# A two-layer graph network on one core: fewer completion signals from the matrix engine in the edge loop

## The chip, the core and the metric

The kernel runs on one core of a Trainium2 chip. The core has a matrix engine (TensorE, PE in the profile, with its weight loads as PEld), a vector engine (VectorE, DVE), a scalar engine (ScalarE, ACT), a general engine that here issues gathers (GpSimd, POOL), and an engine that only issues transfers (SyncE, SP; its transfers run on 16 DMA engines). Each engine works through its own program in order; engines wait for one another on semaphores, counters that an instruction raises when it is done (`.then_inc`) and that another instruction waits for (`wait_ge`). The metric is the device time of one execution in microseconds (us).

## What is computed

A node table `x` (6250 nodes, 128 columns) and 200000 edges, sorted by their target node, go through two layers.

```python
h = relu(layernorm(x))
# layer 0: attention over the edges, 4 heads of 32
xp = (h @ W).reshape(n, 4, 32)
e  = leaky_relu(a_s[src] + a_d[dst]);  e = exp(e - segment_max(e, dst)[dst])
alpha = e / segment_sum(e, dst)[dst]
x = x + relu(segment_sum(alpha * xp[src], dst) + bias)
# layer 1: edge attributes, then neighbours
h = relu(layernorm(x))
edge_agg = segment_sum(edge_attr @ We + be, dst)
x_comb   = concat([h, edge_agg])
neigh    = segment_sum(x_comb[src], dst)
out = x + relu((x_comb + neigh) @ W1 + b1) @ W2 + b2
```

## The kernel before, in words

The edges are cut into 87 groups of 2304 (`NG` groups, 18 columns `J` of 128 edges each). The groups are handled one after another by an `item` function on each engine; the engines' items overlap only through the order in which each is written. Because the edges are sorted by target, a group touches one window of at most 128 target nodes.

For group n the engines do this, in this order:

- GpSimd gathers the 2304 source rows of group n + 2 into `V[b]` (two buffers), in 18 indirect transfers of 128 rows (`gather`, L892). It may overwrite `V[b]` when the products of group n that read it are done, and waits for that on `vm_b`, in three portions of 6 columns (`QUART`, `QN` = 3).
- SyncE loads the edge attributes of group n + 2 into `AT[b]` (`load_attributes`, L528, waits on `am_b`) and behind it the running sums of window n (`load_sums`, L577), and stores results, among them the adjacency block of group n - 1 (`store_adjacency`, L604, 1176 KB).
- TensorE turns running maxima over partitions (a transposition `thruP` L1267, signal `thruT_b`; a transposition `tailT` L1272, signal `tailT_b`; a product `cback` L1275, signal `cback_b`), sums the peaks of the window (`mg`, L1293, signal `mg_b`), looks each edge's target values up (`lk`, L1309, signal `look`), sums the edge attributes (`attribute_sums`, L1262, signal `am_b`), and sums the weighted gathered rows, the V products (L1326, three portions, each with a signal on `vm_b`). Before the last portion it projects the finished rows of window n - 1 (`project_window`, signal `ym_f`, awaited by VectorE in `finish_projection`).
- Between these steps TensorE also builds the group's part of a bf16 adjacency table, in 18 chunks of 128 edges (`adjacency`, L1232 and L1234). Each chunk lands in one of three PSUM banks, raises `ab_mm`, and ScalarE copies it to SBUF (`keep_adjacency`, written as L928, `xsb<-pt` or `xsb<-pa`, raising `ab_ev`). Chunk c may be computed when chunk c - 3 is copied (chunk 17 when chunk 15 is). Chunks 0 to 2 follow `mg`, 3 to 5 the lookup, 6 to 8 the attribute sums, 9 to 14 the V products, and 15 to 17 come in the next item, behind `cback`.
- VectorE makes the marks from which the chunks are computed (`edge_marks`), scans the maxima (`tails`, L1804, which waits for `thru_c` and `tailT_b`; then L1813, which waits for `cback_b`), updates the peaks (L1845, the first to wait for `mg_b`), finishes the rows of the last window, and weights V.

The start of an item is thus a chain over three engines: V products, chunks 9 to 14 (PE and ACT in turn), the thru transposition, its copy by ACT, the tail transposition, the tails scan on DVE, `cback` on PE, chunks 15 to 17, `mg` on PE, peaks on DVE, lookup, attribute sums, V products of the next group.

45 of the groups (from group 39 on) also carry a job: 7 to 28 products (`job`, L1253) that use what is stored of the second layer; the first of them waits until chunk 14 is copied. Groups 2 to 31, 46 to 51 and 58 to 81 run in loops over pairs of groups, the others are written out one by one (`SPANS`).

## Time and profile before

| | us |
|---|---|
| median of three timed runs (4109.96 to 4118.82) | 4118.80 |
| the profiled execution, its own time | 4097.19 |
| its span, first to last instruction | 4095.30 |
| POOL busy | 1512.0 |
| DVE busy | 1790.0 |
| ACT busy | 1105.5 |
| PE busy (matmuls) | 2054.2 |

The page gives for each engine the time in which its instructions ran, the share of the span, and in its fifth part the groups of instructions with the idle time of the engine just ahead of them and what ended most of it. No engine is busy for more than half of the span. An idle time put down to "remote" ended by a semaphore whose raising instruction had ended longer before; "issue" is idle time that no semaphore ended just then. The timeline gives start, length, engine, line and operation, and in brackets the idle time ahead of an instruction and what ended it.

### The profile page before, as it was taken

To read this page: it belongs to the slowest core of one execution; us is meant where nothing else is said; L and a number is where in the kernel's file an instruction comes from. 1 tells how busy PE (TensorE), PEld (TensorE's weight loads), DVE (VectorE), ACT (ScalarE), POOL (GpSimd) and SP (SyncE) were. 2 spreads that over 40 slices of the span, in tenths; PEclk is the share of its full clock that TensorE was granted. 3 is DMA by queue.
4 is the path that set the end of the run, shared out by engine and by line. 5 is a ranking of instruction groups with operands and counts; after the bars stand their busy time and mean duration, and the time that the engine had idled before them with its cause. 6 is when DMAs were issued, how large, how long until landed. Compare 5 with 4: busy or idle time off the path is not lost.

```text
span 4095.3 us, 61604 instructions
## 1 busy us (share of the span) xinstructions
PE 2054.2 (50%) x16302; PEld 1573.1 (38%) x16302; DVE 1790.0 (44%) x6265; ACT 1105.5 (27%) x2343; POOL 1512.0 (37%) x1625
## 2 busy tenths in 40 slices
PE   4334343434444445465544545544544554455788
PEld 4233232323333334343433434333433343344666
DVE  5444353534444445454543444433443444345222
ACT  3222232323232323232322323222322222233100
POOL 3544434343434343534343343343344334333000
PEclk8667676666666666666777777777777777776899
DMA  9434343343434343444443353443443344333665
GB/s 188 108 103 131 102 128 105 111 121 106 126 104 130 99 139 119 131 135 133 131 136 113 116 161 117 150 128 116 121 152 121 114 132 143 118 119 112 220 193 170
DMA packets 395179, 532.46 MB, mean 130 GB/s; under 512 B 115603, under 2 KB 346723, under 8 KB 383665
## 3 DMA queue, kind: packets, MB, share of 16 engines
q1 hardware_dynamic: 344939, 415.35, 32.7%
q0 software_dynamic: 50112, 115.56, 10.8%
q8 instruction: 61, 1.00, 0.1%
q14 instruction: 67, 0.55, 0.0%
HBM read 385.48 MB, written 145.24 MB: 130 GB/s over the span
## 4 chain that ended last, share of the span: by engine, by line
another core or an unknown queue 33%; PE 25%; issue 17%; DVE 11%; ACT 5%; DMA 4%; ACTq 4%; SPq 1%; DVEq 0%
PE pv L1262 8%; ACT xsb L928 4%; PE pt L1253 4%; ACTq L995 3%; DMA state<-zpart 2%; PE pv L1326 2%; PE pt L1232 2%; PE pv L1383 2%; DVE tabb L1614 1%; PE pa L1309 1%; PE pa L1232 1%; PE pt L1383 1%; DVE big L1898 1%; PE pm L1272 1%
## 5 line engine op out<-in xcount | busy, mean ns | idle before, releaser
L892 POOL DMA_INDIRECT big<-table,idx x1566 | 1485.0, 948 | 2208.1 <-PE pv L1326 1721.2
L928 ACT ACTIVATE xsb<-pt 128x343 f32 x1042 | 482.4, 463 | 1967.4 <-remote 1103.0
L1804 DVE TENSOR_TENSOR_SCAN tails<-thruT,pm 4x128 f32<-4x128 f32 x87 | 35.6, 409 | 1840.5 <-PE pm L1272 1468.6
L1232 PE MATMUL pt<-tabb 128*128 128x343 bf16 x1042 | 387.6, 372 | 816.1 <-issue 631.6
L1232 PEld LDWEIGHTS pt<-tabb 128*128 128x128 bf16 x1042 | 107.6, 103 | 929.1 <-issue 709.9
L1262 PE MATMUL pv<-big 128*128 128x128 f32 x3132 | 448.2, 303 | 7.1 <-ACT big L928 7.0
L1262 PEld LDWEIGHTS pv<-big 128*128 128x128 f32 x3132 | 415.7, 214 | 29.4 <-ACT big L928 10.1
L1326 PE MATMUL pv<-big 128*128 128x133 f32 x3132 | 390.7, 279 | 0.0
L1326 PEld LDWEIGHTS pv<-big 128*128 128x128 f32 x3132 | 368.0, 190 | 4.3
L928 ACT ACTIVATE xsb<-pa 128x343 f32 x521 | 241.3, 463 | 463.2 <-remote 328.7
L1614 DVE TENSOR_TENSOR tabb<-pc,keyp 128x2064 bf16<-128x2064 bf16 x261 | 319.6, 1224 | 0.0
L1253 PE MATMUL pt<-tabb,pro 128*128 128x384 bf16 x315 | 109.7, 524 | 340.1 <-ACT xsb L928 258.0
L1232 PE MATMUL pa<-tabb 128*128 128x343 bf16 x521 | 194.9, 374 | 166.7 <-issue 115.9
L1898 DVE TENSOR_TENSOR big<-big,pm 128x768 f32<-128x768 f32 x261 | 233.5, 950 | 27.8 <-ACT pm L928 27.8
L1272 PE MATMUL pm<-ident,pre 128*4 128x128 f32 x87 | 32.2, 370 | 388.5 <-ACT thruT L928 267.3
L1234 PE MATMUL pt<-tabb 128*128 128x49 bf16 x1041 | 224.1, 215 | 0.0
L1253 PEld LDWEIGHTS pt<-tabb,pro 128*128 128x128 bf16 x315 | 43.1, 151 | 390.4 <-ACT xsb L928 253.3
L928 ACT ACTIVATE big<-selb 128x2304 f32<-128x2304 bf16 x87 | 184.0, 2115 | 1.0 <-issue 1.0
L1272 PEld LDWEIGHTS pm<-ident,pre 128*4 128x4 f32 x87 | 9.1, 105 | 407.7 <-issue 407.5
L1232 PEld LDWEIGHTS pa<-tabb 128*128 128x128 bf16 x521 | 58.4, 112 | 230.6 <-issue 138.9
L1614 DVE TENSOR_TENSOR tabb<-pc,lop 128x768 bf16<-128x768 bf16 x261 | 144.3, 553 | 3.2
L1614 DVE TENSOR_TENSOR selb<-pc,drp 128x2304 bf16<-128x2304 bf16 x87 | 116.2, 1336 | 0.0
(336 smaller groups left out, 3285.4 us busy)
## 6 DMA issues: line engine op xcount, KB each, us to landing
adj<-xsb SPq DMA_DIRECT2D x87, 1176.0 KB
big<-in_edge_attr_dram SPq DMA_DIRECT2D x87, 1152.0 KB
selb<-rel SPq DMA_DIRECT2D x87, 576.0 KB
pro<-adj SPq DMA_DIRECT2D x28, 896.0 KB
big<-table,idx POOLq DMA_INDIRECT x1566
state<-sums SPq DMA_DIRECT2D x87, 130.5 KB
sums<-state SPq DMA_DIRECT2D x87, 130.5 KB
pro<-adj SPq DMA_DIRECT2D x12, 672.0 KB
```

The costliest lines, as they stand in the source:

```text
L892: pool.indirect_dma_start(out=V[b][:, j, 0:rows], out_offset=None, in_=table, in_offset=bass.IndirectOffsetOnAxis(ap=index[b][:, j:j + 1], ...
L928: return nc.scalar.activation(out_, in_, func, **kw).then_inc(s(name), 1)
L995: _, at = nc.values_load_multi_w_load_instructions(offs[0:1, bass.DynSlice(n * OW + lo, hi - lo)], engines=[mybir.EngineType.Activation], ...
L1232: ins = nc.tensor.matmul(to, ohl[:, c, :], ohk[:, c, 0:KW], start=True, stop=alone)
L1234: ins = nc.tensor.matmul(to.rearrange("p (q x) -> p q x", q=NPARTS)[:, :, 0:HP], ohl[:, (c - 1) % J, :], ohc[:, (c - 1) % J, 0:NB].rearran ...
L1253: ins = nc.tensor.matmul(jobP, jobT[:, q, :, h], yt[q][:, h, :], start=(i == 0), stop=(i == total - 1))
L1262: ins = nc.tensor.matmul(sumA[b], SEL[b][:, j, :], AT[b][:, j, :], start=(j == 0), stop=(j == J - 1))
L1272: nc.tensor.transpose(tailT, pre1[:, :, J - 1], ident[:, :]).then_inc(s("tailT_b"), 1)
L1326: ins = nc.tensor.matmul(sumV[b], SEL[b][:, j, :], V[b][:, j, 0:TAB], start=(j == 0), stop=(j == J - 1))
L1383: ins = nc.tensor.matmul(pay[k][0:rows, 0:NK * C], winT[k][:, q, 0:rows, h], yt[q][:, h, :], start=(i == 0), stop=(i == total - 1))
L1614: return v.tensor_tensor(to.rearrange("p j (w e) -> p j w e", e=2), v_in, at, ALU.is_equal)
L1898: v.tensor_tensor(v4, v4, wps[:, js, :].rearrange("p j (h a) -> p j h a", a=1) .to_broadcast([128, QUART, H, F]), ALU.mult).then_inc(s("vw ...
```

## The change

Four signals of TensorE are raised less often, and the waits are counted anew; no instruction that computes is added, removed or moved.

- `ab_mm` is raised by chunks 2, 5, 8, 11, 14, 16 and 17 alone (`TOLD`), 7 times a group in place of 18. ScalarE waits once for each of these before the first copy that it covers, so it copies chunk 9 when chunk 11 is computed, chunk 12 when 14 is, and chunk 15 when 16 is. VectorE's `edge_marks` waits for the next raised chunk (8 and 14 of the group before, 2 of its own) in place of chunks 6, 12 and 0.
- `vm_b` is raised once a group, behind the last V product. GpSimd waits once, ahead of the first of the 18 gathers.
- `am_b` goes: SyncE's load of the attributes of group n + 2 waits for `vm_b` of group n; ScalarE's copy of the selection loses the second wait.
- `ym_f` is raised for the last group alone; elsewhere VectorE waits for `vm_b` of the group in which the projection ran.

```diff
+TOLD = tuple(c for c in range(J) if c % 3 == 2 or c == J - 2)
+def told(c):
+    return sum(1 for at in TOLD if at < c - 1) + 1
...
             def load_attributes(n, b, start):
-                after(sp, s("am_b"), n, 2)
+                after(sp, s("vm_b"), n, 2)
...
+                if n is not None and not (isinstance(n, int) and n < 2):
+                    pool.wait_ge(s("vm_b"), n - 1)
+                    pool.sem_inc(s("turn"), 1)
                 for j in range(J):
-                    if n is not None and j % QUART == 0 and not (isinstance(n, int) and n < 2):
-                        pool.wait_ge(s("vm_b"), n * QN + (j // QUART + 1 - 2 * QN))
-                        pool.sem_inc(s("turn"), 1)
                     pool.indirect_dma_start(
...
                 for c in range(lo, hi):
-                    act.wait_ge(s("ab_mm"), n * J + (c + 1))
+                    if c == lo or told(c + 1) > told(c):
+                        act.wait_ge(s("ab_mm"), n * len(TOLD) + told(c + 1))
...
-                    act.wait_ge(s("vm_b"), n * QN - QN)
-                after(act, s("am_b"), n, 2)
+                    act.wait_ge(s("vm_b"), n - 1)
                 a(SEL[b], selH, ACT.Copy, "selc_b")
...
-                nc.tensor.matmul(finY, fhT[:, C:2 * C], wew[:, :], start=False, stop=True).then_inc(s("ym_f"), 1)
+                ins = nc.tensor.matmul(finY, fhT[:, C:2 * C], wew[:, :], start=False, stop=True)
+                if isinstance(m, int) and m == NG - 1:
+                    ins.then_inc(s("ym_f"), 1)
...
-                    ins.then_inc(s("ab_mm"), 1)
+                    if c in TOLD:
+                        ins.then_inc(s("ab_mm"), 1)
...
-                attribute_sums(3, J).then_inc(s("am_b"), 1)
+                attribute_sums(3, J)
...
-                    ins.then_inc(s("vm_b"), 1)
+                ins.then_inc(s("vm_b"), 1)
...
-                dve.wait_ge(s("ab_mm"), n * J + (6 * t + 7 - J))
+                dve.wait_ge(s("ab_mm"), n * len(TOLD) + ((1, told(7), told(13))[(t + 1) % 3] - (t < 2) * len(TOLD)))
...
-                after(dve, s("ym_f"), m)
+                if isinstance(m, int) and m == NG - 1:
+                    dve.wait_ge(s("ym_f"), 1)
+                else:
+                    dve.wait_ge(s("vm_b"), m + 2)
```

ScalarE's program in the looped groups, at the copies of chunks 12 to 14 and the copy of the thru row behind them, before (a row in brackets names the semaphores it waits for):

```order
L928 ACTIVATE xsb<-pt 128x7x49
L1006 REGISTER_ALU
L928 ISA [waits ab_ev,ab_mm]
L928 ACTIVATE xsb<-pa 128x7x49
L1006 REGISTER_ALU
L928 ISA [waits ab_ev,ab_mm]
L928 ACTIVATE xsb<-pt 128x7x49
L393 REGISTER_ALU
L928 ACTIVATE thruT<-pm 4x128 [waits tails_b,thruT_b]
```

The same place after the change:

```order
L1014 REGISTER_ALU
L1016 REGISTER_ALU [waits ab_mm]
L935 ISA [waits ab_ev]
L935 ACTIVATE xsb<-pt 128x7x49
L1016 REGISTER_ALU
L935 ISA [waits ab_ev]
L935 ACTIVATE xsb<-pa 128x7x49
L1016 REGISTER_ALU
L935 ISA [waits ab_ev]
L935 ACTIVATE xsb<-pt 128x7x49
L401 REGISTER_ALU
L935 ACTIVATE thruT<-pm 4x128 [waits tails_b,thruT_b]
```

One wait for TensorE stands ahead of three copies in place of one ahead of each; the waits for ScalarE's own last copy (`ab_ev`) stay.

GpSimd's gathers of one even group in the loop, before:

```order
L890 ISA [waits idx0]
L892 DMA big<-table,idx 128x144 [waits vm_b]
L892 DMA big<-table,idx 128x144 x5
L890 REGISTER_ALU
L892 DMA big<-table,idx 128x144 [waits vm_b]
L892 DMA big<-table,idx 128x144 x5
L890 REGISTER_ALU
L892 DMA big<-table,idx 128x144 [waits vm_b]
L892 DMA big<-table,idx 128x144 x5
```

And after, the same group and the one behind it:

```order
L896 ISA [waits idx0]
L899 DMA big<-table,idx 128x144 [waits vm_b]
L899 DMA big<-table,idx 128x144 x17
L899 DMA big<-table,idx 128x144 [waits idx1,vm_b]
L899 DMA big<-table,idx 128x144 x17
```

The 18 gathers stay; the first of them now waits for the last V product of its buffer and not for the first third of them.

## Rows read from the trace of the kernel before

**Rows 1.** The page: the span, and costliest groups with the idle time before them.
```profile
span 4095.3 us, 61604 instructions
...
L892 POOL DMA_INDIRECT big<-table,idx x1566 | 1485.0, 948 | 2208.1 <-PE pv L1326 1721.2
...
L1804 DVE TENSOR_TENSOR_SCAN tails<-thruT,pm 4x128 f32<-4x128 f32 x87 | 35.6, 409 | 1840.5 <-PE pm L1272 1468.6
```

**Rows 2.** Timeline (start, length in us) of PE, one looped group without a job.
```profile
1191.36 1.53 PE L1326 MATMUL pv<-big 128*128 128x133 f32 x12
...
1193.21 0.19 PE L1234 MATMUL pt<-tabb 128*128 128x49 bf16 x1
...
1221.37 0.65 PE L1293 MATMUL pm<-peaks,selb 128*128 128x13 bf16 x18 [1.07 <-DVE peaks L1650]
...
1224.71 0.67 PE L1309 MATMUL pa<-node,selb 128*128 128x24 bf16 x18
...
1233.16 1.53 PE L1326 MATMUL pv<-big 128*128 128x133 f32 x12
```

**Rows 3.** Timeline of ACT, same group: copies of chunks 9 and 14, thru row.
```profile
1199.24 0.46 ACT L928 ACTIVATE xsb<-pt 128x343 f32 x1 [7.38 <-remote]
...
1216.20 0.47 ACT L928 ACTIVATE xsb<-pt 128x343 f32 x1 [1.65 <-remote]
1216.69 0.27 ACT L928 ACTIVATE thruT<-pm 4x128 f32<-4x128 f32 x1
```

**Rows 4.** Timeline of POOL, same group: the first and the last of 18 gathers.
```profile
1190.51 0.95 POOL L892 DMA_INDIRECT big<-table,idx  x1 [17.82 <-PE pv L1326]
...
1211.77 0.95 POOL L892 DMA_INDIRECT big<-table,idx  x1 [0.30 <-issue]
```

**Rows 5.** Timeline of DVE, same group.
```profile
1194.52 0.28 DVE L1665 TENSOR_TENSOR state<-state,fold 128x128 f32<-128x128 f32 x1
...
1217.58 0.41 DVE L1804 TENSOR_TENSOR_SCAN tails<-thruT,pm 4x128 f32<-4x128 f32 x1 [22.71 <-PE pm L1272]
...
1219.00 0.22 DVE L1813 SCALAR_TENSOR_TENSOR logit<-pm,cin,logit 128x4 f32<-128x4 f32 x1
...
1222.35 0.15 DVE L1845 TENSOR_SCALAR pen<-pm 128x1 f32<-128x1 f32 x1
```

**Rows 6.** Timeline of ACT, last two groups, no gathers: chunk 9, chunk 9 again.
```profile
3770.73 0.46 ACT L928 ACTIVATE xsb<-pt 128x343 f32 x1 [1.47 <-PE pt L1234]
...
3793.46 0.47 ACT L928 ACTIVATE xsb<-pt 128x343 f32 x1 [1.51 <-PE pt L1234]
```

**Rows 7.** Timeline of ACT, a group written out: the copy of chunk 0.
```profile
1703.97 0.47 ACT L928 ACTIVATE xsb<-pt 128x343 f32 x1 [14.22 <-remote]
```

**Rows 8.** Timeline of PE, one looped group with a job.
```profile
2882.36 1.53 PE L1326 MATMUL pv<-big 128*128 128x133 f32 x12
...
2916.15 0.60 PE L1293 MATMUL pm<-peaks,selb 128*128 128x13 bf16 x18
...
2927.35 1.53 PE L1326 MATMUL pv<-big 128*128 128x133 f32 x12
```

**Rows 9.** Timeline of POOL: first gathers beside groups 2, 32, 45, 57, 81.
```profile
232.00 0.94 POOL L892 DMA_INDIRECT big<-table,idx  x1 [16.71 <-PE pv L1326]
...
1480.76 0.94 POOL L892 DMA_INDIRECT big<-table,idx  x1 [19.20 <-PE pv L1326]
...
2002.71 0.95 POOL L892 DMA_INDIRECT big<-table,idx  x1 [18.30 <-PE pv L1326]
...
2519.92 0.95 POOL L892 DMA_INDIRECT big<-table,idx  x1 [19.08 <-PE pv L1326]
...
3602.20 0.95 POOL L892 DMA_INDIRECT big<-table,idx  x1 [22.29 <-PE pv L1326]
```

**Rows 10.** Timeline of SP's transfer issues, same group as rows 2: attributes, adjacency store.
```profile
1229.50 0.33 SPq L528 DMA_DIRECT2D big<-in_edge_attr_dram  x1
...
1235.85 0.69 SPq L604 DMA_DIRECT2D adj<-xsb  x1
```

More of the change, by code:

```diff
@@ L75 @@
 OW = J + 2
+assert J % 3 == 0 and NEND % 3 == 0
 RT = -(-NCH // 128)
@@ L375, in gnn_kernel @@
             thru_c cont_b log_b pre1_b tailT_b tails_b cback_b carry_b pre2_b pkl_b pk_b mg_b mgs_b mnew_b nu_b
-            sh_b fd_b fold_b sttr stcp look lks_b w_b wp_b vw_b am_b vm_b ms_b merged rel_tr rel_c rel_out rel_in selt_b oh_b ab_mm ab_ev adj_out
+            sh_b fd_b fold_b sttr stcp look lks_b w_b wp_b vw_b vm_b ms_b merged rel_tr rel_c rel_out rel_in selt_b oh_b ab_mm ab_ev adj_out
             fin x1_f nmr_f h_f ftr_f ht_f ym_f y_f xb_f xb_out y_out sum_in y_ready tab1_done tab1_out
@@ L1670, in add_sums @@
             def add_sums(n, b):
-                dve.wait_ge(s("vm_b"), n * QN + QN)
+                after(dve, s("vm_b"), n)
                 dve.wait_ge(s("ms_b"), n * 2 + 2)
```

## The prediction, as put on record before the run

> **What bounds the kernel now.** I read the page first, then one group of the edge loop on all five engines. On the page [rows 1] no engine is the bound: GpSimd's gathers, the largest single group of work, wait longer for TensorE's V products (1721 us) than they take (1485 us), and the tails scan of VectorE, a 0.4 us instruction that comes once a group, stands behind 1840 us of idle time, 1469 of them ended by a small transposition on TensorE. So I looked at what TensorE waits for there.
>
> Let T be the end of a group's V products. In the group of [rows 2] T = 1191.36 + 1.53 = 1192.89, and the next T is 1233.16 + 1.53 = 1234.69: a period of 41.8 us. Chunks 9 to 11 come straight behind the V products; the last is computed at 1193.40, T + 0.5. Yet ScalarE, which sat idle for 7.38 us, copies chunk 9 only at T + 6.3, chunk 14 at T + 23.3 and the thru row at T + 23.8 [rows 3]. The chunks between follow singly: six copies in 16.96 us, 3.4 us apart. A copy itself takes 0.46 us. The idle time is put down to "remote": the raising instruction had ended long before its semaphore rose. In the last group but one, beside which nothing is gathered, chunk 9 is copied at once (PE released it) and a whole period takes 22.7 us [rows 6].
>
> What lies beside the slow stretch is the gather: its 18 transfers are issued from T - 2.4 to T + 18.9 [rows 4]. I read it so: while gathers run, the signals of TensorE get through late and one after another, some 3.4 us each, until about 4.4 us behind the last issue (T + 23.3), when the rest comes through together (chunk 14 and thru row 0.5 us apart). VectorE's and ScalarE's own signals are not late: chunk computations follow copies within the same 3.4 us steps. I call the stretch the shadow; it ends 25.7 us after the first gather (1190.51). Behind it the group runs as without gathers: tails at T + 24.7, the use of `cback` at T + 26.1, of `mg` at T + 29.5, and 12.3 us from there to the next T [rows 5, 2].
>
> The Trainium skill, "TensorE: Matmul & The Clock Gate", section "The cost: per-tile semaphore tail", says that completion increments of matmuls serialize, about 26 ns each. Outside the gathers the trace agrees (the copy of chunk 9 above starts 0.1 us behind its chunk); beside them it measures over a hundred times as much. By the page's figure, 15 signals fewer in 87 groups would be worth 34 us at most (estimate).
>
> **The change part by part.** The signals per group fall from 18 to 7 (`ab_mm`), 3 to 1 (`vm_b`), 1 to 0 (`am_b`) and 1 to 0 (`ym_f`).
>
> *Chunk signals, in the shadow.* Before, eight signals had to pass from T to the thru row: `vm_b`, chunks 9 to 14, `thruT_b`. After, `vm_b` and chunk 11 come ahead of the first gather, chunk 14 and `thruT_b` are left.
>
> *The gather starts later.* It is admitted by the last V product, no longer by the first third. A third takes 1.5 us and the projection lies between, so the first third ended some 3.2 us ahead of T and the first gather came 0.8 us behind it (estimate from rows 2 and 4). After the change it comes at T + 0.8, and the shadow ends at T + 0.8 + 25.7 = T + 26.5, 3.2 us later than now. What is gathered is used two groups on, so lateness of the data itself costs nothing: over a period lies between. But whatever waits for the end of the shadow pays the 3.2 us.
>
> *The new course of a group without a job.* Chunk 11's signal at T + 0.5 is prompt; three copies of 0.47 us and chunk 14 behind them come to about T + 3. It and `thruT_b` are the first two signals behind the first gather. Before, the second such signal (chunk 9, behind `vm_b`) was used 8.7 us after the first gather; so the thru row is copied at T + 9.5. From there to the tails scan it takes 0.9 us without delay (1216.69 to 1217.58) and 3.4 for `tailT_b`: T + 13.8. To the use of `cback` 1.4 and 3.4: T + 18.6. Chunk 16's signal is next, T + 22.0; ScalarE then copies chunk 15, on which chunk 17 waits, and TensorE, in order, comes to `mg` at T + 23.2 and is through at T + 24. `mg_b` stands behind chunk 17's signal and is seen when the shadow ends: L1845 at T + 26.8. With the 12.3 us from there, the period is 39.1 us. The looped groups without a job take (1480.76 - 232.00) / 30 = 41.6 us [rows 9], so 2.5 us are won 30 times: 75 us.
>
> *Groups with a job, looped.* 24 periods from 2519.92 to 3602.20 are 45.1 us each; with the seven looped ones from 2002.71 on, 31. In [rows 8] `mg` ends at T + 32.9 (2916.75 - 2883.89) and the next T is 12.1 us later. The job's products wait for the copy of chunk 14, so they now start at about T + 8 in place of T + 24 and fill time in which TensorE idles. The last part of them stands ahead of `mg` and behind chunk 17, so `mg` comes near T + 29.4 and the period is 41.5: 3.5 us less. Two of the hand-overs may well take over 4 us instead of 3.4, so I take 2.5: 31 x 2.5 = 77 us.
>
> *Groups written out.* They take 40.1 us ((2002.71 - 1480.76) / 13, [rows 9]), nearer to the 39.1 that the end of the shadow now allows. I put them at no change; the bounds are a gain of 1 and, should they wait for the later end of the shadow at the tails, a loss of 3.2 us, for 22 groups.
>
> *Attributes and sums loaded later.* The load of the attributes is now issued at T and not 5.2 us ahead of it (1229.50 against 1234.69, [rows 10]). Queued behind it on SyncE are the sums of the window, the input rows, two small stores and the adjacency store, issued 6.4 us behind the load. The sums were used at 1194.52, T + 1.6, with no idle time before [rows 5]; now they land 5.2 us later, by T + 7 at most, and VectorE stands there until then. Behind that stands the tails scan, due at T + 13.8: the cover is 6.8 us, and if it were gone the loss would be what is missing of it. The attributes are needed two groups on, the stored adjacency buffer at chunk 0 two groups on: both covered by more than 20 us.
>
> *At nothing:* `ym_f` (its successor `vm_b` is awaited by the instruction just ahead in `add_sums`); the later `edge_marks` waits (chunk 8 lies ahead of the V products, chunk 14 and 2 ahead of the lookup); copies of chunks 0 and 3 starting two chunks later (ScalarE's next work, `fold`, waits for VectorE's peaks, which start from the same `mg`; without that cover it would be under 1 us a group).
>
> Sum: 75 + 77 = 152 us of the profiled execution's 4097.2: 3945. The median of the runs shown is 21.6 us above that execution, so **3970 us**, 3.6% less.
>
> **The rivals.**
>
> *Sooner still.* If the fewer signals also pass faster, `mg_b` comes inside the shadow and `look` is what waits for its end: 9.3 us remain from the lookup's end (1225.38) to T, a period of 36 us. That is 5.5 us in 30 groups, some 4 in 22, up to 8 in 31: 3600 to 3850, say 3800 when it holds in part. For it: chains in which signals pass at once take 22.7 us. Against: the 3.4 us are there with few signals queued as well, and in the group of [rows 7] the signals of `mg` and chunk 0 were late by a wait of 14.2 us although ScalarE had copied all else.
>
> *`cback` waits for the end of the shadow.* From its use to the next T it is 1234.69 - 1219.00 = 15.7 us, so the period is 42.5: 0.9 lost in 30 groups, 2.6 won in 31, some 2 lost in 22. About 4095: within or just beyond 0.3%.
>
> *Slower: the tail transposition itself waits for the end.* Then fewer signals bought nothing and the later gather costs 3.2 us: tails at T + 26.9, 17.1 us to the next T (1217.58 to 1234.69), a period of 44.0. That is 2.4 lost 30 times, 1 won 31 times, 3.7 lost 22 times: 4240. It decides once `tailT_b` is not through by T + 26.5, that is if three signals need more than 8 us each. For it: [rows 7]; against: the 3.4 us.
>
> *Signals are cheap and the gather slows something else.* Then the change is worth the 34 us of the page's rule or nothing: 4085 to 4119.
>
> **How the numbers follow.** The forecast has 0.55, sooner 0.16, `cback` 0.13, slower 0.11, cheap 0.05. About 0.3% (12 us) is what a measurement here can tell from no change. Faster by more than that: the first two, most of the third's lower half, half of the last: 0.78. Within: 0.09. Slower: 0.13, with a part of the third. The forecast's own range is 3920 to 4050; the one for all cases, from the sooner rival in part to the upper edge of the third, is 3820 to 4120, with some 0.1 left out at either end.
>
> **What would show it.** In the trace after: gathers starting 0.8 us behind the last V product; copies of chunks 9 to 11 within 3 us of T; the thru row near T + 9.5, tails near T + 14, L1845 near T + 27 in both looped kinds; a period near 39 without a job and near 42.5 with one. It is wrong if the tails scan still ends its wait with the gathers, if L1845 comes well inside the shadow, or if VectorE's L1665 waits for the sums past T + 10.

## The result, and the profile after

The changed kernel takes 4049.0 us (median of eight runs, 4044.3 to 4055.0) against 4113.3 us (eight runs, 4107.3 to 4118.8): a ratio of 0.9845, 95% interval 0.9834 to 0.9855. The forecast was 3970 us, with a range of 3820 to 4120. The sign was right, and under half of the size came. The profiled execution took 4043.29 us, 53.9 less than the one of before.

The page of the profile after, with the lines that answer to [rows 1], and the tails scan from the view by groups of instructions (busy time and mean of one, then the idle time ahead and what ended most of it):

```profile
span 4041.4 us, 60148 instructions
...
L899 POOL DMA_INDIRECT big<-table,idx x1566 | 1501.1, 959 | 2140.3 <-PE pv L1336 1653.4
...
L1858 DVE TENSOR_SCALAR pen<-pm 128x1 f32<-128x1 f32 x87 | 13.4, 154 | 547.5 <-remote 547.5
```

```profile
L1817 DVE TENSOR_TENSOR_SCAN tails<-thruT,pm 4x128 f32<-4x128 f32 x87 | 35.3, 405 | 90.7 <-PE pm L1282 61.2 <-issue 26.9 <-remote 2.6
```

The wait ahead of the tails scan went from 1840.5 to 90.7 us, far more than forecast. Much of it came back elsewhere: 547.5 us now stand ahead of L1858 (L1845 before), the first use of `mg_b`. Where the 54 us came from shows in the first gathers beside groups 2, 32, 45, 57 and 81, as in [rows 9]:

```profile
240.70 0.94 POOL L899 DMA_INDIRECT big<-table,idx  x1 [18.57 <-PE pv L1336]
...
1469.47 0.94 POOL L899 DMA_INDIRECT big<-table,idx  x1 [18.56 <-PE pv L1336]
...
2003.43 0.94 POOL L899 DMA_INDIRECT big<-table,idx  x1 [18.65 <-PE pv L1336]
...
2498.89 0.94 POOL L899 DMA_INDIRECT big<-table,idx  x1 [17.25 <-PE pv L1336]
...
3557.70 0.94 POOL L899 DMA_INDIRECT big<-table,idx  x1 [21.52 <-PE pv L1336]
```

| stretch | periods | before | after | won |
|---|---|---|---|---|
| looped, no job (2 to 32) | 30 | 41.63 | 40.96 | 20 |
| written out (32 to 45) | 13 | 40.15 | 41.07 | -12 |
| 45 to 57, half of them looped, jobs | 12 | 43.10 | 41.29 | 22 |
| looped, job (57 to 81) | 24 | 45.10 | 44.12 | 23 |

One looped group without a job, T = 1180.53 + 1.53 = 1182.06. Timeline of PE (start, length), answering to [rows 2]:

```profile
1180.53 1.53 PE L1336 MATMUL pv<-big 128*128 128x133 f32 x12
...
1195.00 0.65 PE L1303 MATMUL pm<-peaks,selb 128*128 128x13 bf16 x18 [3.51 <-remote]
...
1210.37 0.66 PE L1319 MATMUL pa<-node,selb 128*128 128x24 bf16 x18 [12.27 <-DVE node L1660]
...
1211.85 5.76 PE L1272 MATMUL pv<-big 128*128 128x128 f32 x30
...
1221.43 1.53 PE L1336 MATMUL pv<-big 128*128 128x133 f32 x12
```

ACT in the same group, the copies of chunks 9 and 14, the thru row, chunks 15 and 0 [rows 3]:

```profile
1182.77 0.46 ACT L935 ACTIVATE xsb<-pt 128x343 f32 x1 [1.84 <-PE pt L1243]
...
1186.17 0.47 ACT L935 ACTIVATE xsb<-pt 128x343 f32 x1
1186.64 0.27 ACT L935 ACTIVATE thruT<-pm 4x128 f32<-4x128 f32 x1
1190.46 0.46 ACT L935 ACTIVATE xsb<-pt 128x343 f32 x1 [3.56 <-PE pa L1243]
...
1208.74 0.47 ACT L935 ACTIVATE xsb<-pt 128x343 f32 x1 [14.58 <-remote]
```

GpSimd, first and last gather [rows 4], and VectorE [rows 5]:

```profile
1182.85 0.94 POOL L899 DMA_INDIRECT big<-table,idx  x1 [18.60 <-PE pv L1336]
...
1204.36 0.94 POOL L899 DMA_INDIRECT big<-table,idx  x1 [0.30 <-issue]
```

```profile
1188.15 0.29 DVE L1675 TENSOR_TENSOR state<-state,fold 128x128 f32<-128x128 f32 x1 [6.21 <-issue]
...
1188.43 0.40 DVE L1817 TENSOR_TENSOR_SCAN tails<-thruT,pm 4x128 f32<-4x128 f32 x1
...
1189.84 0.22 DVE L1826 SCALAR_TENSOR_TENSOR logit<-pm,cin,logit 128x4 f32<-128x4 f32 x1
...
1208.50 0.16 DVE L1858 TENSOR_SCALAR pen<-pm 128x1 f32<-128x1 f32 x1 [11.91 <-remote]
```

The shift of 54 us is the sum of the last column. The group falls into two halves. Until T + 9 everything passes at once: thru row at T + 4.6, tails at T + 6.4, `cback` used at T + 7.8, chunk 15 copied at T + 8.4. Then almost nothing does: `mg` ends at T + 13.6, but L1858 sees it at T + 26.4, 25.7 us behind the first gather.

### The profile page after: what moved, and what is told of

It reads as the page before. It is cut to its first block, busy times and chain, and to the rows that moved or that the text cites. A ratio compares the mean times of both kernels' runs of the same rounds, so it can differ in the third digit from the quotient of the medians.

```text
span 4041.4 us, 60148 instructions
## 1 busy us (share of the span) xinstructions
PE 2129.1 (53%) x16302; PEld 1654.0 (41%) x16302; DVE 1814.3 (45%) x6265; ACT 1102.4 (27%) x2343; POOL 1528.1 (38%) x1625
## 3 DMA queue, kind: packets, MB, share of 16 engines
q0 software_dynamic: 50112, 115.56, 10.9%
## 4 chain that ended last, share of the span: by engine, by line
another core or an unknown queue 35%; PE 27%; DVE 14%; issue 12%; DMA 6%; ACT 4%; ACTq 1%; SPq 1%; DVEq 0%
PE pv L1272 8%; PE pv L1336 7%; PE pt L1263 4%; ACT xsb L935 3%; DMA state<-zpart 3%; PE pt L1241 2%; DVE tabb L1624 2%; DMA state<-sums 2%; PE pv L1393 1%; PE pa L1319 1%; DVE big L1911 1%; PE pa L1241 1%; DVE fy L1743 1%; ACTq L1002 1%
## 5 line engine op out<-in xcount | busy, mean ns | idle before, releaser
L899 POOL DMA_INDIRECT big<-table,idx x1566 | 1501.1, 959 | 2140.3 <-PE pv L1336 1653.4
L1272 PE MATMUL pv<-big 128*128 128x128 f32 x3132 | 526.4, 339 | 8.3 <-ACT big L935 8.1
L1272 PEld LDWEIGHTS pv<-big 128*128 128x128 f32 x3132 | 496.1, 249 | 28.6 <-ACT big L935 12.1
L1336 PEld LDWEIGHTS pv<-big 128*128 128x128 f32 x3132 | 368.0, 190 | 4.3
L1319 PE MATMUL pa<-node,selb 128*128 128x24 bf16 x1566 | 55.7, 179 | 539.8 <-DVE node L1660 539.7
L1319 PEld LDWEIGHTS pa<-node,selb 128*128 128x128 bf16 x1566 | 48.9, 101 | 558.3 <-DVE node L1660 557.7
L1858 DVE TENSOR_SCALAR pen<-pm 128x1 f32<-128x1 f32 x87 | 13.4, 154 | 547.5 <-remote 547.5
L1675 DVE TENSOR_TENSOR state<-state,fold 128x128 f32<-128x128 f32 x87 | 25.9, 297 | 405.9 <-issue 228.0
L1782 DVE TENSOR_REDUCE tabb<-pt 128x128 f32<-128x384 f32 x45 | 25.1, 557 | 383.7 <-PE pt L1263 347.9
L1241 PE MATMUL pa<-tabb 128*128 128x343 bf16 x521 | 185.0, 355 | 18.3 <-ACT xsb L935 18.2
L1826 DVE SCALAR_TENSOR_TENSOR logit<-pm,cin,logit 128x4 f32<-128x4 f32 x87 | 19.3, 222 | 333.7 <-remote 279.0
L1263 PE MATMUL pt<-pro 128*128 128x384 bf16 x476 | 153.6, 510 | 0.0
```

The source lines that it names most:

```text
L899: pool.indirect_dma_start(out=V[b][:, j, 0:rows], out_offset=None, in_=table, in_offset=bass.IndirectOffsetOnAxis(ap=index[b][:, j:j + 1], ...
L1241: ins = nc.tensor.matmul(to, ohl[:, c, :], ohk[:, c, 0:KW], start=True, stop=alone)
L1263: ins = nc.tensor.matmul(jobP, jobT[:, q, :, h], yt[q][:, h, :], start=(i == 0), stop=(i == total - 1))
L1272: ins = nc.tensor.matmul(sumA[b], SEL[b][:, j, :], AT[b][:, j, :], start=(j == 0), stop=(j == J - 1))
L1319: ins = nc.tensor.matmul(lk[:, j, :], selT[:, j * 128:(j + 1) * 128], parts[b], start=True, stop=True)
L1336: ins = nc.tensor.matmul(sumV[b], SEL[b][:, j, :], V[b][:, j, 0:TAB], start=(j == 0), stop=(j == J - 1))
```

## The experiments

The kernel before took 4004 to 4113 us (medians) on the chips used, so each run is given as a ratio to it on the same chip, with the 95% interval. Line numbers shift by some lines from kernel to kernel.

### Which edit did it

Two theories stood for why signals pass until T + 9 and not later. "Traffic": they pass only while other transfers, such as the attribute load, keep the gathers' own packets off the DMA engines. "Age": whatever flows, a signal passes in the first 9 us behind the first gather and is held to the end of the gathers later. Four kernels, each with other parts of the change.

`e3_chunks_alone`, the kernel before with the chunks by threes alone (and without `ym_f` and ScalarE's wait for `am_b`):

> The kernel before with the chunks signalled by threes and the projection without a signal; the gathers by thirds at T-2.4 and the attribute load at T-5 as before. Theory 'traffic': gathers' packets flow by themselves from T on until the store begins, so the few signals pass late: thru row T+9 to T+20, period 39 to 41.5 without a job, 4000 to 4090. Rival 'age': as in the run with early gathers and late attributes, 3960.

```diff
+                    if c in TOLD:
+                        ins.then_inc(s("ab_mm"), 1)
```

`e4_late_gather_alone`, the kernel before with one edit:

> The kernel before with one edit: the gathers wait for the last V product and start at T+0.8, all signals stay. Theory 'traffic': the attribute load is over by T, the packets flow from T+1.5, the eight signals pass singly as before, the shadow ends 3.2 us later and all behind it too: 3 us more in some 80 groups, 4250 to 4370. Rival 'age': the first signals fall into the first 9 us after the first gather, chunks 9 to 14 and the thru row pass by T+8, mg_b waits for the end at T+26.5 as in the changed kernel: 4050 to 4110.

```diff
+                    pool.wait_ge(s("vm_b"), n * QN - QN)
                 for j in range(J):
-                    if n is not None and j % QUART == 0 and ...:
-                        pool.wait_ge(s("vm_b"), n * QN + (j // QUART + 1 - 2 * QN))
```

`e1_attr_early`, the changed kernel with `am_b` back:

> The changed kernel, with one part undone: the load of the attributes is admitted by the attribute sums again, 5 us ahead of the last V product (T). Theory 'traffic': in the changed kernel the signals from T to T+9 pass at once only because SyncE's attribute load (1152 KB from T on) and then the adjacency store keep the gathers' packets off the DMA engines; gathers' packets that flow by themselves hold TensorE's signals. With the load out of the way the packets flow from about T+1.5, the thru row comes at T+9 or later in place of T+4.5, the tails past T+13, and the time is 4070 to 4200 us. Rival 'age': a signal raised in the first 9 us after the first gather passes, whatever flows, later ones are held to the end of the gathers: nothing changes, 4049 within 12 us.

```diff
-                after(sp, s("vm_b"), n, 2)
+                after(sp, s("am_b"), n, 2)
...
-                attribute_sums(3, J)
+                attribute_sums(3, J).then_inc(s("am_b"), 1)
```

`e2_gather_early`, the changed kernel with `vm_b` by thirds and the gathers in three portions:

> The changed kernel, with one part undone: V products signal by thirds again and the first gather is admitted 2.4 us ahead of T. Chunks by threes and the late attribute load stay. The shadow should end at T+23.3 in place of T+26.5. Theory 'traffic': the attribute load covers T+1 to T+5 as now, thru row by T+6, the peaks' use of mg at T+23.5, 3 us earlier in all groups: 3 us in some 50 groups without a job and 2 to 3 in 31 with one, about 3830 to 3900. Rival 'age': the 9 us end at T+6.6, tails pass, cback is held to T+23.3: period 39 without a job, about 3960.

```diff
+                    if n is not None and j % QUART == 0 and ...:
+                        pool.wait_ge(s("vm_b"), n * QN + (j // QUART + 1 - 2 * QN))
```

| run | first gather | attribute load | chunk signals | us | ratio |
|---|---|---|---|---|---|
| before | T - 2.4 | early | single | 4109.7 | 1 |
| e3 | T - 2.4 | early | by threes | 4072.4 | 0.9923 (0.9896 to 0.9950) |
| e2 | T - 2.4 | at T | by threes | 4007.8 | 0.9763 (0.9733 to 0.9794) |
| e4 | T + 0.8 | early | single | 3949.4 | 0.9612 (0.9584 to 0.9640) |
| e1 | T + 0.8 | early | by threes | 3940.4 | 0.9596 (0.9568 to 0.9624) |
| after | T + 0.8 | at T | by threes | 4049.0 | 0.9845 (0.9834 to 0.9855) |

"Traffic" had e3 right; e1, e2 and e4 missed both theories. The later gathers alone are worth 3.9%, the edit that the forecast priced as a cost of 3.2 us a group. The fewer signals are worth 0.8% with early gathers (e3) and 0.2% with late ones (e1 against e4), the latter within the intervals. The later attribute load costs 2.5% with late gathers and wins 1.6% with early ones. In e4, with every signal still raised, ACT's copies of chunks 9 to 14 and the thru row (T = 1177.47 + 1.53 = 1179.00) come without a pause:

```profile
1179.30 0.46 ACT L927 ACTIVATE xsb<-pt 128x343 f32 x1 [1.33 <-PE pt L1233]
...
1182.49 0.47 ACT L927 ACTIVATE xsb<-pt 128x343 f32 x1 [0.18 <-ACT xsb L927]
1182.99 0.27 ACT L927 ACTIVATE thruT<-pm 4x128 f32<-4x128 f32 x1
```

In [rows 3] the same six copies took 16.96 us, here 3.2.

### Where the gathers start

`e6_late_mid_waits`, e1 with GpSimd's waits ahead of the 7th and 13th gather back:

> The run with the early attribute load (first gather at T+0.8, 3940 us) with GpSimd's waits and its own signals between the gathers (ahead of the 7th and the 13th) put back, on a count that is always reached. Theory 'start': the early signals pass because the first gather comes behind T, the pauses between the gathers are nothing: 3940 within 15 us. Rival 'pauses': GpSimd's own signals and waits in the middle of the gathers are what made TensorE's signals late in the kernel before: the thru row is late again, 4000 us or more.

```diff
+                    if n is not None and j in (QUART, 2 * QUART) and ...:
+                        pool.wait_ge(s("vm_b"), n - 1)
+                        pool.sem_inc(s("turn"), 1)
```

`e8_gather_middle`, e1 with `vm_b` raised behind the second third of the V products too, which admits the first 12 gathers:

> The run with the early attribute load with the first gather admitted by the second third of the V products, about T-1.0, between T-2.4 (4072 us with chunks by threes) and T+0.8 (3940). Theory 'burst': what matters is whether the V products' last signal and chunk 11's come when gathers already run: the thru row is late again, 4000 to 4080. Rival 'gradual': each us of later start lets more signals pass, 3990 to 4010, or the shadow's end 1.8 us earlier outweighs it: 3900.

```diff
-                ins.then_inc(s("vm_b"), 1)
+                    if q > 0:
+                        ins.then_inc(s("vm_b"), 1)
```

`e7_gather_latest`, e1 with one more wait ahead of the first gather:

> The run with the early attribute load with the gathers held back further, until ScalarE has copied the thru row (T+4.7 in place of T+0.8). Theory 'nine us from the first gather': signals pass for 9 us from the first gather on, now to T+14: mg_b (T+10.5) and the lookup's signal (T+13.5) pass at once, and what is held to T+30.5 is the weighting or the V products: a period of 36 us or less, 3600 or below. Rival 'end': whatever waits for the end of the gathers waits 4 us longer, as the prediction had it: 44.8 us a group, 4250.

```diff
                     pool.wait_ge(s("vm_b"), n - 1)
                     pool.sem_inc(s("turn"), 1)
+                    pool.wait_ge(s("thru_c"), n)
```

e6: 0.9635 (0.9595 to 0.9674), so the waits between the gathers do nothing. e8: 0.9650 (0.9610 to 0.9690), as a whole the same as e1; "burst" (0.973 to 0.993 as ratios) is out, and "gradual" (0.949, or 0.971 to 0.976) did not have it either. By stretches e8 is not the same: against e6, on the same chip, its looped groups without a job take 38.6 us and not 40.2, those from 57 to 81 with one 42.2 and not 39.7. e7: 1.0393 (1.0343 to 1.0442), as "end" had it: 8.3% above e1, 3.8 us a group for a start some 4.7 us later. So from T + 0.8 on work behind the gathers pays for a later start, between T - 2.4 and T + 0.8 it is outweighed. In e7 (T = 1141.39) `mg_b` is seen at T + 15.6, 10 us behind the first gather, but the lookup, over at T + 18.3, only at T + 31.4, 4.1 us behind the last gather: some prompt microseconds do follow a later start, and they win nothing.

### What is held

`e5_sums_ahead`, e1 with all attribute sums ahead of the lookup's wait; `e9_one_product_mg`, e1 with one product for `mg`.

> The run with the early attribute load (3940 us) and one more edit: all 18 attribute sums stand ahead of the lookup's wait, in the stretch of T+12 to T+26 in which TensorE only waits, in place of 3 ahead and 15 behind the lookup; their signal (and the load of the next attributes) comes earlier with them. Theory 'sums': behind the held signals TensorE's attribute sums set the start of the V products (they end 6.6 us behind the lookup, VectorE's first weighted third is ready 2.9 us earlier), so groups without a job win 2.5 us and groups with one 0 to 2: 3780 to 3870. Rival: the weights are late anyway, or the sums in groups with a job now delay the lookup by 5 us: 3930 to 4050.

```diff
-                attribute_sums(0, 3)
+                attribute_sums(0, J).then_inc(s("am_b"), 1)
...
-                attribute_sums(3, J).then_inc(s("am_b"), 1)
```

> The run with the early attribute load (0.96 of the kernel before), with mg as one product in place of 18: the sums of the window's peaks are left out but for the last column, so the result is not the reference's; no signal and no wait changes. Theory 'instructions': beside the gathers every TensorE instruction (product and weight load, with or without a signal) passes late, from 0.2 us each just behind the first gather to 1 us each later, and a signal is seen when all ahead of it are through; mg_b stands behind 36 of them. With 2 it is seen by T+12, the lookup runs at T+14, and its signal, behind 36 more, waits for the end at T+26.5: a period of 38.7 in place of 40.9 without a job, ratio 0.93 to 0.945. Rival 'signals': what is late is the signal itself, mg_b is still held to T+26.5: 0.96.

```diff
-                for j in range(J):
-                    ins = nc.tensor.matmul(mg, selH[:, j, :], peaks[:, j, :], start=(j == 0), stop=(j == J - 1))
+                ins = nc.tensor.matmul(mg, selH[:, J - 1, :], peaks[:, J - 1, :], start=True, stop=True)
```

e5 lost: 1.0027 (1.0009 to 1.0046) against 0.9596, more than even the rival had (0.956 to 0.985 as ratios), and for a reason that neither side had named. Each of the 18 sums is two matmul instructions here, 36 in all. PE, T = 1215.38, gathers issued from 1216.17 to 1237.68:

```profile
1226.45 3.54 PE L1272 MATMUL pv<-big 128*128 128x128 f32 x14
1231.71 0.27 PE L1272 MATMUL pv<-big 128*128 128x128 f32 x1 [1.72 <-issue]
1233.81 0.37 PE L1272 MATMUL pv<-big 128*128 128x128 f32 x1 [1.83 <-issue]
1235.90 0.37 PE L1272 MATMUL pv<-big 128*128 128x128 f32 x1 [1.73 <-issue]
1238.01 0.37 PE L1272 MATMUL pv<-big 128*128 128x128 f32 x1 [1.73 <-issue]
1239.41 0.37 PE L1272 MATMUL pv<-big 128*128 128x128 f32 x1 [1.03 <-issue]
1241.51 3.80 PE L1272 MATMUL pv<-big 128*128 128x128 f32 x17 [1.73 <-issue]
```

All but the last of these instructions raise no signal, and none waits for one. The first 14 take 3.54 us; then TensorE gets through one in 1.4 to 2.1 us until 3.8 us behind the last gather's issue, and the last 17 take 3.80 us again. So what is late in the shadow is TensorE's instructions, not its signals alone, and work put there to be hidden isn't.

e9, which leaves out the sums of all columns but the last, so that its result is not the reference's, came between the two forecasts, 0.9487 (0.9451 to 0.9522). Its VectorE (T = 1156.5) says more than its time:

```profile
1166.64 0.15 DVE L1857 TENSOR_SCALAR pen<-pm 128x1 f32<-128x1 f32 x1
1166.71 0.16 DVE L1859 TENSOR_REDUCE mgs<-pm 128x4 f32<-128x12 f32 x1
1168.64 0.15 DVE L1747 TENSOR_SCALAR fy<-fy 128x1 f32<-128x1 f32 x1 [1.77 <-remote]
1170.75 0.22 DVE L1864 SCALAR_TENSOR_TENSOR newold<-mgs,pen,newold 128x4 f32<-128x4 f32 x1 [1.96 <-remote]
...
1180.55 0.16 DVE L1655 TENSOR_TENSOR shr<-node 128x4 f32<-128x4 f32 x1 [1.23 <-remote]
1181.96 0.22 DVE L1742 SCALAR_TENSOR_TENSOR fy<-fy,fve 128x1 f32<-128x1 f32 x1 [1.24 <-remote]
```

`mg_b` is seen 10.1 us behind T, the forecast's T + 12. From there VectorE's own small steps, each waiting for a signal of VectorE itself, come 0.7 to 2.1 us apart until 4.0 us behind the last gather's issue, so the lookup still ends at T + 27. The lateness is not TensorE's alone. That `mg_b` passed because fewer products stand ahead of it is likely, but not shown: it was also raised 1 us earlier.

### The pace of the gathers

The theory then was "backlog": 18 gathers issued 1.25 us apart leave something that is worked off more slowly, and what the engines send waits behind it. A pause is a GpSimd memset of 13 columns and a wait for it, which delays the next gather by 0.61 us; further ones in a row take less.

```diff
+                    if n is not None and j in PAUSES:
+                        for i in range(k):
+                            pool.memset(step[:, :], 0.0).then_inc(s("pace"), 1)
+                            pool.wait_ge(s("pace"), ...)
```

e10 and e11 are e1 with one and with three of these behind each gather; e12 is e1 with the 7th gather waiting for `look`:

> The run with the early attribute load with one small GpSimd memset and a wait for it behind each gather (about 0.4 us; the gathers are issued 1.6 to 1.7 us apart in place of 1.25). Theory 'backlog': gathers are issued faster than what they leave behind is worked off, 18 of them leave the 4 us of lateness seen at the end (about 0.24 us each), and TensorE's instructions wait in that backlog; at 1.6 us no backlog grows and nothing is held: a period near 18 x 1.65 + 1 = 31 us, ratio 0.75 to 0.8. Rival 'beside': any gather in flight slows TensorE whatever the pace, the shadow just lasts 6 to 7 us longer: ratio 1.08 to 1.13.

> The same with three memsets behind each gather, about 2.3 us from gather to gather. Theory 'backlog': nothing is held, the gathers themselves take 18 x 2.3 = 41 us and set the period, about 42 us: ratio 0.97 to 1.03. Rival 'beside': the shadow lasts 45 us, all in it is late: ratio 1.3 or more.

> The run with the early attribute load with the gathers in two bursts: six from T+0.8 to T+8, the other twelve behind the lookup's signal. Theory 'backlog' or 'instructions': the lateness starts anew with each burst, mg_b and the lookup's signal pass between them (lookup near T+14), the second burst and its end at about T+33 hold the attribute sums or the V products: a period of 34 to 39, ratio 0.82 to 0.93. Rival 'beside': all that is behind the later end waits for it, 46 us or more, ratio 1.08 or more.

Then a pause behind every second and third gather of e1, behind every second of the kernels before and after, and two other patterns:

> The run with the early attribute load with one pause (memset and wait, 0.7 us) behind every second gather, so 1.6 us a gather on average in place of 1.25 (3940 us, 0.96) and 1.93 (0.862). Theory 'backlog' (what the gathers leave behind is worked off at about 1.5 us a gather; no backlog, no late signals): the period is GpSimd's 18 x 1.6 = 29 us or a little above, ratio 0.74 to 0.79. Rival 'pause itself': each pause lets GpSimd drain, two gathers in a row already hold TensorE: 34 us or more, 0.85 or above.

> The same with the pause behind every third gather, 1.48 us a gather on average. Theory 'backlog': at or just under the rate at which it is worked off, so a period of 27 to 31 us, 0.70 to 0.79. Rival 'pause itself': three in a row hold TensorE for longer, 0.87 or above.

> The kernel before, with all of its signals and its early gathers, and the pause behind every second gather. Theory 'signals are cheap without a backlog': the 18 chunk signals, three of the V products and the two others cost next to nothing, the time is within 1% of the changed kernel with the same pause, 0.75 to 0.79. Rival 'signals cost beside any gather': 2 us and more a group slower than that kernel, 0.04 above its ratio.

> The changed kernel as it is, with the pause behind every second gather. Theory 'signals are cheap without a backlog': within 1% of the kernel before with the same pause, 0.75 to 0.79, or slightly slower where the late attribute load delays the sums' load. Rival 'signals cost beside any gather': 0.04 less than the kernel before with the pause.

> The run with the early attribute load with the same total pause as behind every second gather (5.4 us a group), but in three pauses of 1.8 us, behind the 6th, 12th and 18th gather. Theory 'backlog': the mean pace alone counts, six gathers leave 1.5 us which the pause works off, period 29 to 31 us, ratio 0.73 to 0.78. Rival 'pause itself' (each memset and wait drains what GpSimd has issued, so the number of pauses counts): six in a row hold TensorE as three in a row did or worse: 0.81 or above.

> The run with the early attribute load with eight short pauses in a group (1.52 us a gather) in place of nine (1.56, ratio 0.735) or six (1.45, 0.81). Theory 'backlog': between the two, and if 1.52 is still at the rate at which it is worked off, GpSimd's own time sets the period, 28.3 us: 0.715 to 0.75. Rival: the backlog already grows at 1.52: 0.76 or above.

The steps in the table are those of an undisturbed group; the mean over all groups is up to 0.04 us more. The period is the mean of groups 2 to 81.

| run | us from gather to gather, mean of the 17 steps | period, us | ratio |
|---|---|---|---|
| e1, none | 1.25 | 40.7 | 0.9596 |
| p3, every third | 1.43 | 32.6 | 0.8098 (0.8062 to 0.8134) |
| c6, three long | 1.45 | 32.5 | 0.7875 (0.7850 to 0.7900) |
| b8, eight | 1.51 | 29.7 | 0.7334 (0.7315 to 0.7353) |
| p2, every second | 1.54 | 29.2 | 0.7354 (0.7324 to 0.7383) |
| e10, each | 1.87 | 34.7 | 0.8617 (0.8585 to 0.8649) |
| e11, each, three | 2.42 | 44.4 | 1.0730 (1.0691 to 1.0769) |
| p2 before | 1.56 | 29.4 | 0.7387 (0.7358 to 0.7417) |
| p2 after | 1.54 | 29.1 | 0.7342 (0.7312 to 0.7371) |
| e12, two bursts | 1.25, one break of 10 | 35.7 | 0.8783 (0.8749 to 0.8816) |

"Beside" is out: slower gathers make the kernel faster by a quarter. From 1.54 on the period is GpSimd's own (18 steps of 1.87 are 33.7 of e10's 34.7). At 1.45 and below there is still lateness; the pace at which it vanishes lies between 1.45 and 1.54, as the theory's estimate of 1.5 had it. e10 and e11 fell short of their forecasts as the pauses took longer than assumed (one 0.61 us, not 0.4), p3 as it lies on the late side of that pace. c6 has nearly the total of p2 (three pauses of 1.7 us), but one of them stands behind the 18th gather: between the 18 it is at p3's pace, and its period is p3's. Its ratio, 0.7875, lies between the two forecasts (0.78 at most, 0.81 at least), and by stretches it differs from p3 (29.6 against 31.1 us in the looped groups without a job, 36.0 against 35.1 from 57 to 81; the two ran on different chips), so the mean pace is hardly all that counts. e12 fits too: a break in the gathers lets the signals pass anew.

The group view of the kernel before with nothing but the pause, all signals in place: the tails scan and the use of `mg` wait for 12.9 and 37.0 us in all, against 1840.5 of [rows 1].

```profile
L1808 DVE TENSOR_TENSOR_SCAN tails<-thruT,pm 4x128 f32<-4x128 f32 x87 | 35.0, 403 | 12.9 <-issue 8.3 <-PE pm L1276 4.6
...
L1849 DVE TENSOR_SCALAR pen<-pm 128x1 f32<-128x1 f32 x87 | 13.4, 154 | 37.0 <-PE pm L1297 31.2 <-remote 5.3
```

And its GpSimd, over two gathers and a pause:

```profile
907.75 0.95 POOL L892 DMA_INDIRECT big<-table,idx  x1 [0.79 <-POOL step L897]
909.00 0.94 POOL L892 DMA_INDIRECT big<-table,idx  x1 [0.30 <-issue]
909.95 0.13 POOL L897 MEMSET step<- 128x13 f32 x1
910.87 0.95 POOL L892 DMA_INDIRECT big<-table,idx  x1 [0.79 <-POOL step L897]
```

With the same pause the kernels before and after differ by 20 us (0.7%). The intervals of the two ratios overlap, but both rest on the same runs of the kernel before; the runs themselves, on one chip, do not overlap (2969 to 2976 us against 2950 to 2956), so the change is still worth something. Both go at GpSimd's pace. The Trainium skill, "TensorE: Matmul & The Clock Gate", section "The cost: per-tile semaphore tail", would make the fewer signals worth 34 us at most (the estimate in the prediction); the 20 us don't contradict it, and as GpSimd hides part of what TensorE saves, they don't measure it either.

The fastest kernels are these: 2952 us for the changed kernel with nine pauses, 0.734 of the kernel before; eight pauses do as well.

## Why the prediction missed

- **What bounds the kernel** was right as a place: the stretch beside the gathers, which ends 25.7 us behind the first (T + 26.4 measured, T + 26.5 forecast).
- **The step that failed** is the price of that stretch: "while gathers run, the signals of TensorE get through late and one after another, some 3.4 us each". It counted signals. e4 keeps all of them and has the six copies in 3.2 us; e5 has late products without signals; p2 before has all signals and no lateness. What counts is the pace of the gathers, which the diff leaves as it is. So of the 75 us forecast for the looped groups without a job 20 came, and of some 60 for the 24 with one 23. That the sign came out right is in good part luck: the 1.6% are what the later gathers won (booked as a cost) less what the later attribute load took (booked at nothing), and the fewer chunk signals, from which the forecast had its gain, are worth 0.2 to 0.8%. "VectorE's and ScalarE's own signals are not late" fell for VectorE with e9, and in the changed kernel too (two of its small steps that wait for VectorE alone, at 1193.57 and 1196.37, follow idle time of 1.2 and 1.7 us); in the group read for it VectorE had no chain of its own beside the late part.
- **The course of a group without a job.** Forecast thru T + 9.5, tails T + 13.8, `cback` T + 18.6, chunk 16 T + 22; measured T + 4.6, 6.4, 7.8 and 8.4. Nothing of it counted, as `mg_b` then waited for the end, where the forecast had put it for another reason (behind chunk 17's signal): L1858 at T + 26.4, so near the T + 26.8 forecast, is luck.
- **The 12.3 us from L1845 to the next T** came to 14.5 (1208.50 to 1222.96), and so of the 2.5 us forecast for 30 groups 0.7 were left. TensorE's 15 attribute sums behind the lookup (30 instructions) took 5.76 us, where before they took 3.59; the V products follow them without idle time in both. First a row of before, then stretches around these sums, before and after (length, busy times, then the granted clock, PEclk):

```profile
1225.74 3.59 PE L1262 MATMUL pv<-big 128*128 128x128 f32 x30
```

```profile
core 0: us, PE busy (x) PEld busy (x) DVE busy (x) ACT busy (x) POOL busy (x), PEclk, DMA share, GB/s
...
1221.00:1225.40 4.40, 3.77 (x51) 3.03 (x51) 4.28 (x28) 3.77 (x7) 0.00 (x0) 0.53 0.05 2
1225.40:1234.70 9.30, 9.30 (x87) 8.98 (x86) 8.86 (x18) 3.58 (x9) 1.89 (x2) 1.00 0.64 216
```

```profile
1196.40:1208.50 12.10, 1.70 (x8) 1.40 (x6) 0.19 (x1) 0.00 (x0) 6.77 (x8) 0.50 0.18 49
1208.50:1211.80 3.30, 1.43 (x24) 1.03 (x25) 3.18 (x21) 2.08 (x5) 0.00 (x0) 0.50 0.19 43
1211.80:1217.70 5.90, 5.90 (x35) 5.89 (x34) 5.46 (x12) 1.80 (x5) 0.00 (x0) 0.61 0.28 102
```

After the change TensorE was busy for 1.70 of 12.10 us ahead of the shadow's end and for 1.43 of the next 3.30, then came to the sums at 1.2 GHz (0.50) and had a mean of 0.61 in them. Before, it had been busy for 3.77 of 4.40 us ahead of them, and they ran at 2.4 GHz (1.00). The forecast moved the wait from the thru row to `mg` and kept what lies behind it at the old price.

- **Groups with a job.** Forecast `mg` at T + 29.4 and 2.5 us won 31 times. In a group with T = 2894.66 chunk 16 is computed by 2904.68, T + 10.0, but its signal is seen when the shadow ends, and chunk 17, the last 14 products of the job and `mg` come behind it, at T + 32.4. The copies of chunks 15 and 16 on ACT there:

```profile
2921.16 0.46 ACT L935 ACTIVATE xsb<-pt 128x343 f32 x1 [21.85 <-remote]
2921.73 0.47 ACT L935 ACTIVATE xsb<-pa 128x343 f32 x1
```

The periods of 44.1 us are 1.0 below those of before. With the early attribute load (e1) they are 40.8: here lies most of the 2.5% that the late load costs. What of it delays the signals wasn't tried apart.

- **The gather starts later** was priced at 3.2 us for whatever waits for the end, and the written-out groups at nothing. They do pay, 0.9 us each; yet the same edit is what let the signals from T to T + 9 pass (e4), a gain of 3.9% that the forecast had no term for. Why a start at T - 1.0 or later does that (in e8 in part) and one at T - 2.4 does not stays open. In the latter, the last third of the V products, the projection and three chunks run beside the first gathers, which fits late instructions but wasn't tried by itself.
- **The late loads**: the sums were forecast to land by T + 7 with nothing lost; VectorE's L1675 starts at T + 6.1 with the tails scan right behind it, as forecast, though the cover of 6.8 us is gone. The rival "`cback` waits for the end" named the right kind of end, one signal too early.
- **Two slips in the sums**, neither of which decides: the looped groups with a job are 30 and not 31 (46 to 51 are six), 2.5 us less; and the `cback` rival comes by its own terms to 4109 us (4119 + 27 - 81 + 44), not 4095.

## What to carry to other kernels

Where signals are late beside a stream of indirect gathers, pace the gathers before thinning the signals: here 0.6 us of pause behind every second one took 26% off the kernel, and the whole change 1.6%. An idle engine beside such a stream is no free place for work; try one piece there and read its issue gaps. When a wait is moved, what stands behind it may run at another clock, so its old duration is not the new one.

## What the runs showed of the hardware

- Gathers of 128 rows by 144 columns, issued 1.25 us apart, make other engines late: next to nothing some 9 us into a group's gathers in e1, then 1.4 to 2.1 us per TensorE product (e5) and 0.7 to 2.1 us per step of VectorE (e9), until about 4 us behind the last issue. With a mean of 1.54 us next to none of it is seen (12.9 and 37.0 us of waits in p2 before).
- The steps of this lateness are near multiples of 0.7 us: from start to start 2.1 and 1.4 us in e5, 0.7, 1.4 and 2.1 us in e9.
- The gathers' own transfers are not what falls behind. In the kernel before no byte moves on the DMA engines from 1214.69 on (the last two columns are DMA share and GB/s), while the copy of chunk 14 waits until 1216.20; in the changed kernel none from 2.3 us behind the last gather's issue until L1858 starts, 4.1 us behind it. The view of the kernel before:

```profile
1214.69:1216.69 2.00, 0.00 (x0) 0.00 (x0) 0.00 (x0) 0.47 (x1) 0.00 (x0) 0.50 0.00 0
```

- What the backlog consists of no run shows. The Trainium skill, "DMA: Bandwidth & Descriptors", section "Why a DMA increments its semaphore by 16 and not by 1", says that each of the 16 DMA engines posts its increment as a write of its own for a transfer issued from GpSimd; by it a group's 18 gathers make 288 such writes (estimate). The trace agrees in number: GpSimd's queue has 50112 packets for 1566 gathers, 32 each, room for 16 of data and 16 such writes. As the profile records them, they too are over by then, so they do not wait on the DMA engines; whether the engines' signals are held by them further on was not tried.
